# Cross-attention and mixture of experts: q projected for two batches at once, in every second step

### What does this kernel compute?

```python
x = x + attn(layernorm(x), ctx); x = x + moe(layernorm(x))      # x: 16 x 100 x 256, ctx: 16 x 361 x 192

def attn(x, y):
    q = (x @ Wq).reshape(b, lq, 16, 64).transpose(0, 2, 1, 3)    # Wq: 256 x 1024
    kv = (y @ Wkv).reshape(b, lkv, 2, 16, 64).transpose(2, 0, 3, 1, 4)
    k, v = kv[0], kv[1]
    p = softmax(einsum('bhid,bhjd->bhij', q, k) * 64 ** -0.5)
    res = einsum('bhij,bhjd->bhid', p, v)
    return res.transpose(0, 2, 1, 3).reshape(b, lq, 1024) @ Wproj + bproj
```

### What was edited?

One q product now covers two batches, 200 columns. In every even step, behind the output projection and ahead of the transposes, q of one pair is projected for both batches of a loop round: pairs 4 to 7 in the first half of the round, pairs 0 to 3 of the next round in its second half. The product goes to columns 200 to 399 of the bank of PV, ScalarE copies it to a q_raw that holds eight pairs, and GpSimd splits it as before, when its step comes. For the first round all eight pairs are projected in the steps 0 to 2 and ahead of them, through banks 2 and 5. One part of the first V moves from the beginning to step 2. xnT is made one batch earlier, so that both batches of a round are there. The loop on all engines is one round shorter, and that round is written out.

```diff
-V_BANKS = (7, 4, 5)
+V_BANKS = (7, 4)
+Q_BANKS = (2, 5, 5, 5)
+TWO = 2 * LQ
-Q_AT = 384
+Q_AT = 2 * LQ
...
+            q_raw = first.enter_context(nc.sbuf_tensor("q_raw", [128, PAIRS, TWO], F32))
...
-            with eng.Fori(1, B // 2 - 1) as it:
+            with eng.Fori(1, B // 2 - 2) as it:
                 for u in range(PER):
                     step(it, u)
+            for u in range(PER):
+                step(B // 2 - 2, u)
...
+        def q_of_step(it, u):
+            if u % 2 or (static(it) and (it == 0 and u < PAIRS or it + 1 >= B // 2 and u >= PAIRS)):
+                return None
+            return (it + 1, (u - PAIRS) // 2) if u >= PAIRS else (it, (u + PAIRS) // 2)
...
-            def project_q(b, g, acc):
+            def project_q(it, g, acc):
                 cols = slice(g * 128, (g + 1) * 128)
                 for k in range(CC):
-                    last = pe.matmul(acc[:, Q_AT:Q_AT + LQ], wq_sb[:, k, cols], xnT[:, k, bass.ds(b * LQ, LQ)], start=k == 0, stop=k == CC - 1)
-                return last
+                    last = pe.matmul(acc, wq_sb[:, k, cols], xnT[:, k, bass.ds(it * TWO, TWO)], start=k == 0, stop=k == CC - 1)
+                last.then_inc(q_in_psum, 1)
+
+            def first_q(i):
+                if i > 1:
+                    pe.wait_ge(q_raw_ready, 2 * i)
+                for g in (2 * i, 2 * i + 1):
+                    project_q(0, g, ps[:, Q_BANKS[i], g % 2 * TWO:(g % 2 + 1) * TWO])
...
                 if static(it) and n == 0:
                     rest_of_first_v()
+                    pe.wait_ge(ld_wq[1], 16)
+                if static(it) and n < 3:
+                    first_q(n + 1)
                 if u % 2 == 1 and past(n, 1) and steps_left(it, u, 2):
...
+                    q_then = q_of_step(it, u - 1)
+                    if q_then:
+                        pe.wait_ge(q_raw_ready, q_then[0] * PAIRS + q_then[1] + 1)
                     for i, lag in enumerate((3, 2)):
...
+                q_now = q_of_step(it, u)
+                if q_now:
+                    if u == PAIRS:
+                        pe.wait_ge(xnT_ready, b + 2)
+                    project_q(*q_now, ps_o[:, Q_AT:Q_AT + TWO])
                 if steps_left(it, u, 1):
                     pe.wait_ge(p_ready, n)
...
-                    if gk == 0:
-                        pe.wait_ge(xnT_ready, b + 2)
                     pe.wait_ge(kq_lo_ready, n + AHEAD)
-                    project_q(bk, gk, ps_kq)
                     project_k(gk, kpar, ps_kq)
...
-                act.activation(kT_hi[:, g % 2, :], acc[:, 0:LKE], ACT.Copy)
-                if not (isinstance(n1, int) and n1 < 3):
-                    act.wait_ge(q_ready, n1 - 2)
-                act.activation(q_raw[:, g % 2, :], acc[:, Q_AT:Q_AT + LQ], ACT.Copy, scale=SCALE).then_inc(kq_hi_ready, 1)
+                act.activation(kT_hi[:, g % 2, :], acc[:, 0:LKE], ACT.Copy).then_inc(kq_hi_ready, 1)
+
+            def q_copy(it, g):
+                act.wait_ge(q_in_psum, it * PAIRS + g + 1)
+                act.wait_ge(q_ready, it * PER - PAIRS + g + 1)
+                act.activation(q_raw[:, g, :], ps_o[:, Q_AT:Q_AT + TWO], ACT.Copy, scale=SCALE).then_inc(q_raw_ready, 1)
...
+                q_now = q_of_step(it, u)
+                if q_now:
+                    q_copy(*q_now)
                 if u % 2 == 1 and past(n, 1) and steps_left(it, u, 2):
```

More of the change, by code:

```diff
@@ L142, in build @@
         q_lo = sb("q_lo", [128, AHEAD, LQ], F32R)
-        q_raw = sb("q_raw", [128, AHEAD, LQ])
         o_hi = sb("o_hi", [128, 2, LQ], F32R)
@@ L203, in build @@
         hT = sb("hT", [128, IC, CHN])
+        with ExitStack() as first:
+            q_raw = first.enter_context(nc.sbuf_tensor("q_raw", [128, PAIRS, TWO], F32))
         silu = sb("silu", [128, I])
@@ L238, in build @@
             "stat_ready", "aggr_ready", "rstd_ready", "xn_ready", "xt_ready", "xnT_ready"))
-        kq_in_psum, kq_hi_ready, kq_lo_ready, q_hi_ready, q_ready = (sem(n) for n in (
-            "kq_in_psum", "kq_hi_ready", "kq_lo_ready", "q_hi_ready", "q_ready"))
+        kq_in_psum, kq_hi_ready, kq_lo_ready, q_in_psum, q_raw_ready, q_hi_ready, q_ready = (sem(n) for n in (
+            "kq_in_psum", "kq_hi_ready", "kq_lo_ready", "q_in_psum", "q_raw_ready", "q_hi_ready", "q_ready"))
         v_in_psum, v_ready = (sem(n) for n in (
@@ L334, in v_unit @@
             if static(b) and b == 0 and g < 7:
-                return (0, g) if 3 <= g < 6 else (1, 0) if g == 6 else (0, None)
+                return (0, g) if 2 <= g < 6 else (1, 0) if g == 6 else (0, None)
             if static(b) and b == 1 and g == 0:
@@ L482, in row_of, with split_q @@
                 return x_sb[:, bass.ds(b, 1), :].rearrange("p o c -> p (o c)")
-            def split_q(n1, g):
-                pool.wait_ge(kq_hi_ready, n1)
-                pool.tensor_tensor(q_hi[:, g % 2, :], q_raw[:, g % 2], one[:].broadcast_to([128, LQ]), ALU.mult).then_inc(q_hi_ready, 1)
+            def split_q(it, u):
+                n1, g = it * PER + u + 1, u % PAIRS
+                raw = q_raw[:, g, u // PAIRS % 2 * LQ:(u // PAIRS % 2 + 1) * LQ]
+                pool.wait_ge(q_raw_ready, (it + u // PER) * PAIRS + g + 1)
+                pool.tensor_tensor(q_hi[:, g % 2, :], raw, one[:].broadcast_to([128, LQ]), ALU.mult).then_inc(q_hi_ready, 1)
                 pool.wait_ge(q_hi_ready, n1)
-                pool.tensor_tensor(q_lo[:, g % 2, :], q_raw[:, g % 2], q_hi[:, g % 2, :].bitcast(F32), ALU.subtract).then_inc(q_ready, 1)
+                pool.tensor_tensor(q_lo[:, g % 2, :], raw, q_hi[:, g % 2, :].bitcast(F32), ALU.subtract).then_inc(q_ready, 1)
             for g in range(AHEAD):
-                split_q(g + 1, g)
+                split_q(0, g)
             def step(it, u):
@@ L497, in step @@
                 if past(n, 0) and pairs_left(it, u, AHEAD - 1):
-                    split_q(n + AHEAD, u + 1)
+                    split_q(it, u + 1)
                 if steps_left(it, u):
@@ L636, in _ @@
             for g in range(AHEAD):
-                finish_k(g, 0, kq_banks[g], halves[g])
+                finish_k(g, 0, kq_banks[g], halves[g]).then_inc(kq_in_psum, 1)
             pe.wait_ge(ld_wq[0], 16)
             pe.wait_ge(xnT_ready, 2)
-            for g in range(AHEAD):
-                project_q(0, g, kq_banks[g]).then_inc(kq_in_psum, 1)
+            first_q(0)
             pe.wait_ge(w_split, 2)
@@ L647, in rest_of_first_v @@
             def rest_of_first_v():
-                for i in range(1, V_FIRST):
-                    project_v(i, 0, v_banks[i])
+                project_v(1, 0, v_banks[1])
                 for i in range(V_FIRST):
@@ L701, in step @@
                     pe.wait_ge(o_ready, groups_before(it, u, 2))
+                    if static(it) and n == 4:
+                        pe.wait_ge(q_raw_ready, PAIRS)
                     if static(it) and n in (4, 6, 8):
@@ L744, in step @@
                     pe.wait_ge(v_ready, VU * (b + 1) + (0 if static(b) and b + 1 >= B else 1 if static(b) and b == 0 else 2))
-                    if not (static(b) and b + 2 >= B):
-                        pe.wait_ge(xn_ready, b + 3)
+                    if not (static(b) and b + 3 >= B):
+                        pe.wait_ge(xn_ready, b + 4)
                         last = transpose_x(0)
@@ L749, in step @@
                         pe.wait_ge(x1n_ready, b)
-                        last = transpose_x(1)
+                    last = transpose_x(1)
                     last.then_inc(xt_ready, 1)
@@ L753, in step @@
                 if has_k:
-                    gk, bk = (u + AHEAD) % PAIRS, it * 2 + (u + AHEAD) // PAIRS
+                    gk = (u + AHEAD) % PAIRS
                     kpar = (u + AHEAD) // PAIRS % 2
-                    if static(it) and n == 0:
-                        pe.wait_ge(ld_wq[1], 16)
                     if static(it) and n in (0, 2, 4):
                         pe.wait_ge(w_split, (3, 4, 6)[n // 2])
-                    if gk == 0:
-                        pe.wait_ge(xnT_ready, b + 2)
                     pe.wait_ge(kq_lo_ready, n + AHEAD)
-                    project_q(bk, gk, ps_kq)
                     project_k(gk, kpar, ps_kq)
@@ L921, in kq_hi, with first_q_copy @@
                 act.wait_ge(kq_in_psum, n1)
-                act.activation(kT_hi[:, g % 2, :], acc[:, 0:LKE], ACT.Copy)
-                if not (isinstance(n1, int) and n1 < 3):
-                    act.wait_ge(q_ready, n1 - 2)
-                act.activation(q_raw[:, g % 2, :], acc[:, Q_AT:Q_AT + LQ], ACT.Copy, scale=SCALE).then_inc(kq_hi_ready, 1)
+                act.activation(kT_hi[:, g % 2, :], acc[:, 0:LKE], ACT.Copy).then_inc(kq_hi_ready, 1)
[3 more added lines that the diff above has]
+                act.activation(q_raw[:, g, :], ps_o[:, Q_AT:Q_AT + TWO], ACT.Copy, scale=SCALE).then_inc(q_raw_ready, 1)
+            def first_q_copy(i):
+                act.wait_ge(q_in_psum, 2 * i + 2)
```

(29 more changed lines are left out.)

### What does the profiler show before the change?

One profiled execution on the slowest core, in us unless ns is written; L12 is line 12 of the kernel. 1 busy time (PEld: TensorE's weight loads), 2 busy tenths in 40 slices (PEclk: granted clock), 3 DMA queues, 4 the chain that ended last, 5 costly groups with the idle time before them and its releaser, 6 DMA issues.

```text
span 830.2 us, 17895 instructions
## 1 busy us (share of the span) xinstructions
PE 801.4 (97%) x6362; PEld 679.4 (82%) x6363; DVE 478.2 (58%) x1028; ACT 421.7 (51%) x1178; POOL 445.2 (54%) x533
## 2 busy tenths in 40 slices
PE   8899999999999999999999999999999997999994
PEld 6678888888888888888888888888889996888873
DVE  4577656655565655555565565566776544455552
ACT  5555555555555555555555555555653233455651
POOL 3556656565665656566565656655500621566663
PEclk9899999999999999999999999999999999899998
DMA  8460000000000000000000000000053323812201
GB/s 287 154 178 19 2 20 2 19 4 15 18 0 18 0 18 1 17 18 0 18 0 18 0 18 0 1 2 1 2 218 127 83 57 146 338 27 36 35 15 17
DMA packets 18793, 40.39 MB, mean 49 GB/s; under 512 B 2396, under 2 KB 14180, under 8 KB 17732
## 3 DMA queue, kind: packets, MB, share of 16 engines
q1 hardware_dynamic: 15428, 36.23, 13.0%
q0 software_dynamic: 3184, 3.30, 2.4%
q10 hardware_dynamic: 144, 0.37, 0.2%
HBM read 32.06 MB, written 8.16 MB: 48 GB/s over the span
## 4 chain that ended last, share of the span: by engine, by line
PE 89%; DVE 3%; issue 2%; POOL 2%; ACT 2%; DMA 2%; DVEq 0%; POOLq 0%
PE ps L599 11%; PE ps L719 11%; PE ps L586 10%; PE ps L697 9%; PE ps L679 8%; PE ps L877 7%; PE ps L578 7%; PE ps L709 7%; PE ps L827 4%; PE ps L888 4%; PE ps L605 4%; PE ps L784 4%; PE ps L591 1%; PE ps L896 1%; DMA out<-y_out,idx 1%
## 5 line engine op out<-in xcount | busy, mean ns | idle before, releaser
L502 POOL TENSOR_TENSOR probs<-probs,rinv 100x722 f32<-100x722 f32 x128 | 178.0, 1391 | 130.5 <-DVE rinv L1221 130.5
L1210 DVE TENSOR_REDUCE nmax<-ps 100x2 f32<-100x722 f32 x128 | 116.2, 908 | 129.7 <-PE ps L679 129.7
L959 ACT ACTIVATE probs<-ps,nmax 100x361 f32<-100x361 f32 x256 | 142.1, 563 | 52.1 <-DVE nmax L1210 51.9
L930 ACT ACTIVATE v_sb<-ps 121x512 f32<-121x512 f32 x96 | 57.2, 597 | 185.4 <-PE ps L605 185.4
L719 PE MATMUL ps<-ident,probs 100*121 100x100 f32 x768 | 106.7, 275 | 0.2 <-POOL probs L502 0.2
L487 POOL TENSOR_TENSOR q_hi<-q_raw,one 128x100 fp32r<-128x100 f32 x128 | 46.0, 359 | 101.1 <-ACT q_raw L925 101.1
L719 PEld LDWEIGHTS ps<-ident,probs 100*121 100x121 f32 x768 | 92.3, 186 | 8.7 <-POOL probs L502 0.6
L1232 DVE COPY pT<-ps 121x600 f32<-121x600 f32 x128 | 98.1, 766 | 0.9 <-PE ps L719 0.9
L578 PEld LDWEIGHTS ps<-xnT,wq_sb 128*128 128x128 f32 x512 | 74.6, 191 | 10.7 <-issue 1.1
L550 POOL TENSOR_TENSOR w_up_lo<-w_ex,w_up_hi 128x1408 fp32r<-128x1408 f32 x16 | 53.5, 3346 | 55.6 <-DMA out<-x_sb 27.1
L697 PEld LDWEIGHTS ps<-pT,v_sb 121*64 121x64 f32 x1536 | 67.6, 137 | 16.5 <-issue 15.5
(11 more groups left out here) (181 smaller groups left out, 1934.2 us busy)
## 6 DMA issues: line engine op xcount, KB each, us to landing
w_ex<-experts SPq DMA_DIRECT2D x7, 2176.0 KB, 13.8
y_raw<-ylay SPq DMA_DIRECT2D x15, 364.0 KB, 3.1
xs_dram<-zeros SPq DMA_DIRECT2D x1, 2838.0 KB, 20.4
w_sh<-experts SPq DMA_DIRECT2D x1, 2176.0 KB, 9.4
xs<-xs_dram SPq DMA_DIRECT2D x16, 129.0 KB, 2.1
out<-x_sb SPq DMA_DIRECT2D x4, 400.0 KB
w_sh<-wkv SPq DMA_DIRECT2D x3, 512.0 KB, 8.2
x_sb<-x SPq DMA_DIRECT2D x3, 400.0 KB
```

What stands on the lines that cost most here:

```text
L502: pool.tensor_tensor(probs[:, buf, :, 0:LKV], probs[:, buf, :, 0:LKV], rinv[:, buf, :].unsqueeze(2).broadcast_to([LQ, 2, LKV]), ALU.mult). ...
L959: last = act.activation(probs[:, buf, h, 0:LKV], ps_s[:LQ, h, 0:LKV], ACT.Exp, bias=nmax[:, buf, h:h + 1], scale=1.0, accum_out=rsum[:, bu ...
L1210: dve.tensor_reduce(nmax[:, buf, :], ps_s[:LQ, :, 0:LKV], AX.X, ALU.max, negate=True).then_inc(nmax_ready, 1)
```

### What were the times without the change?

| what | before |
|---|---|
| median of 3 runs | 831.44 us (830.62 to 831.69) |
| the profiled execution's own time | 831.96 us |
| its span in the profile | 830.2 us |
| TensorE (PE) busy | 801.4 us, 97% of the span |
| weight loads (PEld), overlapping PE | 679.4 us, 82% |
| VectorE / ScalarE / GpSimd busy | 58% / 51% / 54% |
| share of PE in the chain that ended last | 89% |
| q products (L578) in that chain | 7% |
| mean granted clock of TensorE | 0.987 |

### What was predicted before the run?

TensorE was taken to bound the attention stage: 44 and 8 us leave, 37.5 us come, 14 us less; 1 us less from the clock, 3 us back for a new wait; net 12 us less, 819 us, range 813 to 825.

### Did it help?

Change in run time: -1.5%.

| what | before | after |
|---|---|---|
| median | 831.40 us (830.62 to 831.69) | 818.83 us (818.38 to 820.44) |
| ratio to before, 95% interval | | 0.9854 [0.9837, 0.9871] |
| span of the profiled execution | 830.2 us | 817.1 us |
| TensorE busy | 801.4 us | 786.6 us |
| instructions of the q products | 512 of 100 columns | 256 of 200 columns |

The account below looks back on a forecast made before the run.

Parts of the forecast that it names:

- TensorE is the limit and its stream can be summed: Attention stage, 140 to 580 us: TensorE busy 440.00 of 440.00 us, so shortening its stream shortens the run; 14 us less.
- Little is won by width alone: Q products on TensorE: one group of 200 columns needs 0.67 us in place of 2 x 0.36.
- 0.08 us as the price of following the q products: First K product, 0.25 us against 0.17 for the second: 0.08 us goes in six of eight steps, 8 us in all.
- The new wait for xnT in step 8 of a round: Q product needs xnT before the transposes of probs and waits for ScalarE's copy: some 0.4 us, seven times, 3 us back.
- The first eight projections run where TensorE idles anyway: Start-up: q projections for the first two batches move into TensorE's idle time, 3.21 us before the first output projection alone.
- 1 us from a shorter stretch at the low clock: Start-up: a shorter idle stretch of TensorE may spare some of the low clock behind it, put at 1 us.
- the net of 12 us: Whole kernel: 14 us less in the stream, 1 us less from the clock, 3 us back from the new wait.
- The way to slower: 200-column products cost more than two of 100, PV waits 0.4 us in 64 double steps: near 843 us; slower 0.04.

### Why was the prediction right in its time, and where its reasoning was not?

The main cause of the 12.6 us is the width of the product. A q projection is a group of four instructions, and a double step is the time from one PV group to the next, two steps on. Two groups with 100 columns cost TensorE 2 x 0.44 us in a double step, one group with 200 columns 0.68 us. With each 200-column product split into two of 100, at the new place and with all else of the change kept, the kernel took 833.67 us, and a double step 9.42 us, exactly as before; with 200 columns it takes 9.21 us. (Of the 833.67 us, 1.6 come from a second stretch at the low clock, which the profiled execution of that kernel had and that of the changed kernel did not.)

- **TensorE is the limit and its stream can be summed: right.** The prediction took each saved piece of that stream as saved time, and forecast 14 us. Between the PVs of steps 9 and 119 lie 55 double steps, and the kernel after was 8.64 us faster over them. The kernel without the stalls was 11.78 us faster there, 0.21 us for each double step, so the stalls took 3.14 us back. From step 119 to step 129 seven q groups of 100 columns are gone, as all q is made earlier: 3.14 us less, 0.45 us each. Relief of ScalarE counted for nothing in the steady part: with a copy of 100 columns put back into every step a double step still took 9.20 us.
- **"Little is won by width alone", and 0.08 us as the price of following the q products: wrong.** This is the step that failed. The prediction read a q group as 0.36 us, from its start to the start of K, and the 0.08 us by which K's first product was longer as a separate price that the new place would save. With 200-column q products put back between V and K, normal double steps stayed at 9.20 us, and the place was worth nothing to the stream. (That kernel took 823.59 us for other reasons: seven waits for the split q, 0.58 us each, and in its profiled execution a second stretch at the low clock, 1.65 us.) The 0.08 us was the last part of the q group itself: 0.36 + 0.08 = 0.44 us, four times 0.11. Eight such instructions in a row took 0.86 us, 0.107 each. The total came out near because both pieces were in the sum, 0.44 us for a group in three of four steps, but under the wrong names: the width was said to give 2 x 0.36 - 0.67 = 0.05 us per pair of groups and gave 2 x 0.44 - 0.68 = 0.20 us.
- **What the 0.107 us is.** With 50 or with 100 columns per instruction the run of q and transposes ended at the same 0.01 us, and a double step took 8.97 us in both. So up to 100 columns something other than the columns sets the time, and at 200 columns the columns do, 0.17 us. That the other thing is the load of the 128 weight columns was not tested by a change of their number. It is supported by the load records, which last 189 ns with 128 weight columns, 168 with 100 and 137 with 64, and by the four router products, with 100 weight columns and only 7 moving ones: they took 0.09 us each, so 0.107 us is no fixed price of an instruction. (From the transposes at 308.77 us to the second K product at 309.93 are 1.16 us. Off go 0.17 for a K product and 0.64 for the transposes, read in the same way in front of a V part, and 0.35 us stay for the four.) The Trainium skill, TensorE: Matmul & The Clock Gate, section LDWEIGHTS (loading the stationary operand), gives about P / 1.2 ns for P columns of weights, by which 128 would take an estimated 107 ns; the 0.86 us for eight agree. In the Trainium skill, section The mechanism of the same page, TensorE: Matmul & The Clock Gate, a list says that a load overlaps with running products only when the row groups differ, while the text above the list also lets a load into the background weight buffer be pulled ahead. Here both use all 128 rows, and four loads and four products of 200 columns took 0.68 us, where 4 x (0.107 + 0.167) = 1.1 us would be needed in series. So they overlap in this trace, as the text has it and not the list.
- **The new wait for xnT in step 8 of a round: right, its size too small per place.** Forecast were seven times 0.4 us, 3 us; measured were five times 0.54 to 0.55 us and once 0.42, 3.1 us in all. At the seventh place, in the first round, a wait of 1.69 us for wp_lo came just before and covered it. TensorE stood 0.44 us longer in front of q, and a q group behind a wait took 0.77 us to the transposes in place of 0.68. With the q product behind the transposes and the router product the double step fell from 8.49 to 7.94 us. The median fell to 817.09 us, but its interval overlaps with that of the changed kernel.
- **The first eight projections run where TensorE idles anyway: wrong.** The wait in front of the first output projection fell only from 3.21 to 3.08 us, and ended 1.42 us later. The prediction put these projections at nothing, but the time is not free; it is a chain that starts with step 3's K: ScalarE copies V and K, then rounds the last weights, VectorE makes their rest, and only then wp_lo. Work ahead of the chain pushes it back. The 0.13 us are ScalarE's copy of q, which left the chain: with a copy put back the wait was 3.22 us. The 1.42 us are the difference of two executions. In the five other kernels with 200-column products at the front the first output projection came 0.7 to 2.3 us later than before. This is ScalarE and VectorE of the kernel before, and below them the same of the kernel after, 1.4 to 1.6 us later:

```profile
31.77 0.47 ACT L922 ACTIVATE kT_hi<-ps 128x362 fp32r<-128x362 f32 x1
...
34.11 0.69 DVE L1255 TENSOR_TENSOR wp_lo<-wp_raw,wp_hi 128x512 fp32r<-128x512 f32 x1
```

```profile
33.33 0.47 ACT L949 ACTIVATE kT_hi<-ps 128x362 fp32r<-128x362 f32 x1
...
35.53 0.69 DVE L1300 TENSOR_TENSOR wp_lo<-wp_raw,wp_hi 128x512 fp32r<-128x512 f32 x1
```

- **1 us from a shorter stretch at the low clock: the trace has it, but the change isn't shown to be its cause.** The wait ahead of it was hardly shorter, 3.08 in place of 3.21 us. The rows by microsecond show the granted clock (the third last column) of the kernel before, and then of the kernel after:

```profile
34.00:35.00 1.00, 0.05 (x1) 0.09 (x1) 0.97 (x3) 0.00 (x0) 0.00 (x0) 0.62 0.00 0
...
40.00:41.00 1.00, 1.00 (x6) 1.00 (x4) 0.00 (x0) 0.00 (x0) 0.45 (x1) 0.50 1.07 279
```

```profile
36.00:37.00 1.00, 0.63 (x5) 0.66 (x6) 1.00 (x3) 0.00 (x0) 0.00 (x0) 1.00 1.39 261
37.00:38.00 1.00, 1.00 (x9) 1.00 (x7) 0.49 (x2) 0.92 (x3) 0.00 (x0) 0.65 0.24 87
...
40.00:41.00 1.00, 1.00 (x5) 0.80 (x3) 0.30 (x3) 0.00 (x0) 0.58 (x1) 0.65 1.04 418
```

  Before, 1.2 GHz is granted for nearly seven microseconds; after, for about three and a half. From the first output projection to the PV of step 5 passed 7.25 us before and 5.57 us after. Part of these 1.68 us is a q group that is no longer there. Two kernels with the very start-up of the changed one, which differed from it only in the columns of the q products from step 8 on, showed the long stretch again and took 6.89 and 6.70 us for this piece, so the short stretch was worth 1.1 to 1.3 us in this execution. Both lengths occur with the same start-up. That the forecast 1 us is in the trace is therefore luck as far as is known, and what decides between the lengths stays open.
- **The sum over all.** In the two traces the changed kernel is 0.26 us ahead at the PV of step 5, gains 0.62 us up to step 9, 8.64 us up to step 119 and 3.14 us up to step 129: 12.66 us. Set against the forecast, from step 9 on the stream gave 11.8 + 3.1 = 14.9 us for 14, and the stalls cost 3.1 us for 3. Up to step 9 only 0.88 us were gained, with 1.1 to 1.3 of them from the clock, though six q groups of 100 columns had left that stretch and only one of 200 had come: the PV of step 3, behind all of the projections moved to the front, came 2.01 us later than before. So the net of 12 us was met partly by luck, as a stream that was sized somewhat too small made up for a start-up whose cost was put at nothing.
- **The way to slower** (200 columns dearer than twice 100, and PV waiting for the q copy) did not occur: 0.68 us is less than 0.88, and no wait for q_raw stands among TensorE's waits between 60 and 560 us.

### What carries over to other kernels?

An fp32 product with few moving columns pays a price that its columns don't set, by the load records that of its weights: here 100 columns cost as much as 50, and two products of 100 columns 0.86 us against 0.68 us for one of 200. So joining two products on the same weights pays while their columns take less time than the load. To price a group of short products, read from the start of what stands ahead to the second product behind it, since part of the group shows as a longer first product of its follower. A place in the stream that is worth nothing by itself may still carry slack: q projected behind the transposes and a V part, in place of ahead of them, made the scores of a later step wait 0.35 us for the split q.

### What did the runs show of the hardware?

- Behind the wait of 3.1 to 3.2 us ahead of the first output projection the granted clock fell to 1.2 GHz in every trace, but for about three and a half microseconds in some and for nearly seven in others, also among kernels with the same start-up. The long stretch cost 1.1 to 1.3 us more up to the PV of step 5. In two traces a second stretch of about three and a half microseconds came behind a later wait of 1.69 us and cost some 1.6 us in each; with the same wait it did not come in the others.
